# An attention block with a mixture of experts: Q and K projected with stationary weights, and items in another order

## The edit

Q and K are projected per head with the weights stationary and four batch rows (half of the batch) moving, 512 columns a matmul, so that they come out with the head's dimension on partitions. The weights' columns are reordered so that a pair's two members lie 64 partitions apart, and the rotation multiplies across partitions, with tables transposed once at the start. The transposes of rotated heads fall away. V is projected for two groups at once, 256 columns a matmul. The items run by pairs of groups and half batches. Projections are pieces of their own in a ring of four PSUM banks, made up to seven steps ahead; five steps of pieces alone stand before the first item, and the step from scores to the transposes of the probabilities is one instead of two. h is split once into hi and lo parts for all rows, not once per item. The weights come in chunks of 512 columns in a ring of four raw buffers. The rows of the first half are done at step 58, and so polynomial, routing and expert tiles of that half stand among the last steps of attention. All loops are unrolled. Cut to its core:

```diff
+def group(m):
+    return 2 * (m // 16) + (m // 4) % 2
+def batch(m):
+    return 4 * ((m // 8) % 2) + m % 4
...
+def done_at(b):
+    return (55 if b < HB else 59) + b
...
+def pieces_at(n):
+    found = []
+    if 57 <= n <= 60:
+        found.append(("H", n - 57, 0))
+    if 0 <= n + 5 < ITEMS:
+        found.append(("Q", (n + 5) // 4, (n + 5) % 4))
+    for ahead, odd in ((5, 0), (3, 1)):
+        if (n + ahead) % 8 == 0 and 0 <= (n + ahead) // 8 < NG:
+            found.append(("K", 2 * ((n + ahead) // 8) + odd, 0))
+    if (n + 1) % 8 < 4 and 0 <= (n + 1) // 8 < NG:
+        found.append(("V", (n + 1) // 8, (n + 1) % 8))
+    return found
...
+RING = 4
...
+UPS_AT = {60: (0,), 61: (1,), 62: (2,), 63: (3,), 64: (4, 5), 65: (6, 7), 68: (8, 9)}
+DOWNS_AT = {66: (0, 1), 67: (2, 3)}
...
+            def rope(kind, x_, r):
+                i, q = NUMBER[kind, x_, r], ROPES[kind, x_, r] % 2
+                dve.wait_ge(s_piece, i + 1)
+                if ROPES[kind, x_, r] > 1:
+                    dve.wait_ge(s_qk, ROPES[kind, x_, r] - 1)
+                from_ = lambda lo, hi: psum[lo:hi, i % RING * 512:(i % RING + 1) * 512].rearrange("p (b t) -> p b t", b=4)
+                to = lambda t, lo, hi: t[lo:hi, q * C:(q + 1) * C].rearrange("p (b t) -> p b t", b=4)
+                over = lambda t, lo, hi: t[lo:hi].unsqueeze(1).to_broadcast([hi - lo, 4, P])
+                dve.tensor_tensor(to(rot_c, 0, P), from_(0, P), over(cos_of[kind], 0, P), ALU.mult)
+                dve.tensor_tensor(to(rot_s, 0, 64), from_(64, P), over(sin_of[kind], 64, P), ALU.mult)
+                dve.tensor_tensor(to(rot_s, 64, P), from_(0, 64), over(sin_of[kind], 0, 64), ALU.mult).then_inc(s_free, 1)
...
+            for n in range(FIRST, LAST):
...
+                if live(n - 2):
+                    dve.wait_ge(s_oT_hi, n - 1)
+                    dve.tensor_tensor(oT_lo[:], bank(PV_BANK), oT_hi[:].bitcast(F32), ALU.subtract).then_inc(s_oT_lo, 1)
+                if live(n - 1):
+                    dve.wait_ge(s_pT_hi, n)
+                    dve.tensor_tensor(pT_lo[:], bank(PT_BANK), pT_hi[:].bitcast(F32), ALU.subtract).then_inc(s_pT_lo, 1)
...
+                late = []
+                for p, (kind, x_, r) in enumerate(pieces_at(n - 1)):
+                    if kind == "H":
+                        continue
+                    if kind == "V":
+                        i = NUMBER[kind, x_, r]
+                        at = slice(r * 2 * P, (r + 1) * 2 * P)
+                        if live(n) and not late:
+                            invert(n)
+                            late.append(n)
+                        dve.wait_ge(s_v_hi, 4 * x_ + r + 1)
+                        dve.tensor_tensor(V_lo[:, at], bank(i % RING, 0, 2 * P), V_hi[:, at].bitcast(F32),
+                                          ALU.subtract).then_inc(s_free, 1)
+                        continue
+                    if kind == "K" and live(n) and not late:
+                        invert(n)
+                        late.append(n)
+                    rope(kind, x_, r)
+                if live(n) and not late:
+                    invert(n)
+                for r in rows_done(n - 2):
+                    h2T_evacuate(r)
+                for r in rows_done(n - 1):
+                    odd_half(r)
...
+            def rope_add(kind, x_, r):
+                i = ROPES[kind, x_, r]
+                q = i % 2 * C
+                pool.wait_ge(s_free, NUMBER[kind, x_, r] + 1)
+                if kind == "Q" and x_ > 1:
+                    pool.wait_ge(s_S, 4 * (x_ - 1))
+                if kind == "K" and x_ > 2:
+                    pool.wait_ge(s_S, 4 * (x_ - 2))
+                if i == 0:
+                    pool.wait_ge(s_cond, 8)
+                pool.tensor_tensor(rotated(kind, x_, r), rot_c[:, q:q + C], rot_s[:, q:q + C], ALU.add).then_inc(s_qk, 1)
...
+            for n in range(FIRST, LAST):
+                for j in UPS_AT.get(n - 1, ()):
+                    expert_lo(j)
+                for i, c in enumerate(CHUNKS):
+                    if c[0] == n:
+                        split_lo(i)
+                ropes = [p for p in pieces_at(n - 1) if p[0] in "QK"]
+                for p in ropes[:1]:
+                    rope_add(*p)
+                if live(n):
+                    q = n % 2
+                    pool.wait_ge(s_inv, n + 1)
+                    v = probs[:].rearrange("p (r s) -> p r s", r=REP)
+                    pool.tensor_tensor(v, v, row_inv[:, q * REP:(q + 1) * REP].unsqueeze(2).to_broadcast([P, REP, P]),
+                                       ALU.mult).then_inc(s_probs, 1)
+                for p in ropes[1:]:
+                    rope_add(*p)
+                for r in rows_done(n):
+                    even_half(r)
+            for j in range(8, 12):
+                expert_lo(j)
...
-            def transposes(m, u):
-                pe.wait_ge(s_qk, m + 1)
-                for r in range(HEADS):
-                    to = bank(T_BANK, r * P, (r + 1) * P) if r < REP else bank(KV_BANK, KT_AT, KT_AT + P)
-                    ins = pe.transpose(to, qk[:, r * P:(r + 1) * P], ident[:])
-                ins.then_inc(s_T, 1)
-            def project(n, u):
-                pe.wait_ge(s_hs_lo, n + 1)
-                pe.wait_ge(s_wa_lo, (n >> 3) * 4 + 4)
-                q = u % 2 * C
-                half = ((n >> 3) & 1) * (4 * WA)
-                h = [(hs_hi[:, q + k * P:q + (k + 1) * P], hs_lo[:, q + k * P:q + (k + 1) * P]) for k in range(KT)]
-                three(bank(Q_BANK), [(*h[k], wa_hi[:, bass.ds(half + k * WA, C)], wa_lo[:, bass.ds(half + k * WA, C)])
-                                     for k in range(KT)])
-                reached(pe, s_qkT, n)
-                three(bank(KV_BANK, 0, 2 * P),
-                      [(*h[k], wa_hi[:, bass.ds(half + k * WA + C, 2 * P)],
-                        wa_lo[:, bass.ds(half + k * WA + C, 2 * P)]) for k in range(KT)]).then_inc(s_qkv, 1)
...
+            def project(kind, c, r):
+                g, half = 2 * (c // 4) + c % 2, c // 2 % 2
+                i, slot = NUMBER[kind, c, r], slot_of(kind, 2 * (c // 4) + c % 2, r)
+                pe.wait_ge(s_hT, 4 * half + 4)
+                pe.wait_ge(s_lo, CHUNK[kind, g, r] + 1)
+                if i >= RING:
+                    pe.wait_ge(s_free, i - RING + 1)
+                three(bank(i % RING), [(*weights(slot, k * P, (k + 1) * P), *h_half(k, half))
+                                       for k in range(KT)]).then_inc(s_piece, 1)
+            def project_v(u, j):
+                i, b = NUMBER["V", u, j], 4 * (u % 2) + j
+                pe.wait_ge(s_lo, CHUNK["V", u // 2, 1] + 1)
+                if i >= RING:
+                    pe.wait_ge(s_free, i - RING + 1)
+                at = lambda k: slice(k * B * P + b * P, k * B * P + (b + 1) * P)
+                three(bank(i % RING, 0, 2 * P),
+                      [(hT_hi[:, at(k)], hT_lo[:, at(k)], *weights(10 + k // 2, k % 2 * 2 * P, (k % 2 + 1) * 2 * P))
+                       for k in range(KT)]).then_inc(s_piece, 1)
...
+            for n in range(FIRST, LAST):
+                if live(n - 1):
+                    probs_transposes(n - 1)
+                if live(n):
+                    scores(n)
+                for kind, x_, r in pieces_at(n):
+                    if kind == "V":
+                        project_v(x_, r)
+                    elif kind == "H":
+                        h2_transposes(x_)
+                        pe.sem_inc(s_piece, 1)
+                    else:
+                        project(kind, x_, r)
...
+                if live(n - 2):
+                    output(n - 2)
+                if live(n - 1):
+                    values(n - 1)
+                for j in DOWNS_AT.get(n, ()):
+                    down(j)
...
```

More of the change, by code:

```diff
@@ L67, in steps @@
[L67 to L75, removed]
+HB = B // 2
+FIRST, LAST = -5, 69
+def group(m):
+    return 2 * (m // 16) + (m // 4) % 2
+def batch(m):
+    return 4 * ((m // 8) % 2) + m % 4
+def live(m):
+    return 0 <= m < ITEMS
+def done_at(b):
+    return (55 if b < HB else 59) + b
@@ new lines, with slot_of @@
+UP_STEPS = ((52, 53, 54, 55), (56, 57, 57, 58), (59, 59, 60, 61))
+DOWN_STEPS = ((62, 62, 63, 63), (66, 66, 67, 67), (69, 69, 69, 69))
+CHUNKS = sorted([c for p in range(NG // 2) for c in pair_chunks(p)]
+                + [(UP_STEPS[e][k], "U", e, k) for e in range(NE) for k in range(KT)]
+                + [(DOWN_STEPS[e][k], "D", e, k) for e in range(NE) for k in range(KT)], key=lambda c: c[0])
+CHUNK = {c[1:]: i for i, c in enumerate(CHUNKS)}
+RAW = 4
+def slot_of(kind, which, part):
+    if kind == "Q":
+        return which % 2 * REP + part
+    if kind == "K":
+        return 8 + which % 2
+    if kind == "V":
+        return 10 + part
+    if kind == "O":
+        return 12 + which % 2 * REP + part
+    return (UP_SLOTS if kind == "U" else DOWN_SLOTS)[which][part]
@@ new lines, in raw_of, with raw_cols, split_view @@
```

(222 more changed lines are left out.)

847 lines of the change are left out of this document (360 added, 487 removed).

## The computation

```python
def reference(x, itok, coeffs, W, b, lora_As, lora_Bs, Wq, Wk, Wv, Wo, bo, gate_w, gate_b, w1, b1, w2, b2):
    # x: (8, 128, 512) f32; 32 query heads in 8 groups, head size 128; 3 experts
    h = x @ W.T + b + 2.0 * (x @ lora_As[itok]) @ lora_Bs[itok]
    q, k, v = h @ Wq, h @ Wk, h @ Wv               # 4096, 1024, 1024 columns
    q, k = rope(q), rope(k)                        # neighbouring columns are rotated as pairs
    x = x + softmax(causal(q @ k.T / sqrt(128))) @ v @ Wo + bo
    h2 = polynomial(coeffs, x)                     # degree 7
    r = mean(abs(h2[:, 38:])) / (mean(abs(h2[:, :38])) + 1e-8)     # per batch row
    score = softmax(concat(h2, r) @ gate_w + gate_b)
    # the first token of a batch row picks its two experts; every token weighs them
    return x + sum(weight * expert(h2) for the two picked)         # expert: act(h2 @ w1 + b1) @ w2 + b2
```

## Where the time went without the edit

| what | value |
|---|---|
| time, median of 3 runs | 829.41 us (828.68 to 829.69) |
| span of the profiled execution | 823.7 us |
| busy share: TensorE, VectorE, ScalarE, GpSimd | 96%, 63%, 47%, 47% |
| TensorE busy in 0 to 52 us, in 52 to 640 us, in 640 to 823 us | 40.86 us, 584.59 us, 169.34 us |
| idle before h2's transposes, in all | 7.3 us in 5 waits |
| idle before the probabilities' transposes, in all | 3.9 us in 5 waits |
| ScalarE's copy to pT_hi, mean, 300 to 500 us | 586 ns |
| granted TensorE clock, mean of 640 to 700 us; elsewhere | 0.91; 1.00 |

### Its profile

The page is one execution under the profiler, slowest core; times in us unless marked ns, Lnnn a source line. Parts: engine busy times, 40 slices in busy tenths (PEclk is TensorE's granted clock), DMA queues, the critical chain, the costliest instruction groups (busy, mean ns, idle before and its releaser), DMA issues.

```text
span 823.7 us, 15091 instructions
## 1 busy us (share of the span) xinstructions
PE 794.8 (96%) x4367; PEld 676.5 (82%) x4367; DVE 519.1 (63%) x819; ACT 384.9 (47%) x1092; POOL 385.0 (47%) x282
## 2 busy tenths in 40 slices
PE   6989999999999999999999999999999878999998
PEld 4777888888888888888888888888887656788886
DVE  3436666666666666666666666666669899463334
ACT  3345455544455545445545445544467774322310
POOL 2385444444444444444444444444446889434520
PEclk9999999999999999999999999999999989999999
DMA  7822100111111110111111101111010011100002
GB/s 237 255 57 76 33 32 32 44 39 32 32 32 35 41 32 32 32 32 32 42 41 32 32 32 32 44 25 26 26 27 14 25 52 39 40 13 14 26 4 99
DMA packets 28585, 37.52 MB, mean 46 GB/s; under 512 B 4288, under 2 KB 13008, under 8 KB 28560
## 3 DMA queue, kind: packets, MB, share of 16 engines
q1 hardware_dynamic: 26944, 34.56, 14.1%
q10 hardware_dynamic: 1184, 1.59, 0.6%
q0 software_dynamic: 432, 1.06, 0.4%
HBM read 35.09 MB, written 2.10 MB: 45 GB/s over the span
## 4 chain that ended last, share of the span: by engine, by line
PE 84%; DVE 7%; SPq 3%; POOL 2%; DMA 1%; ACT 1%; issue 1%; POOLq 0%; DVEq 0%
PE psum L891 23%; PE psum L893 23%; PE psum L892 23%; PE psum L985 6%; PE psum L951 4%; PE psum L974 3%; DMA raw_a<-in_L_attn_Wv 1%; DVE h L695 1%; DVE h L686 1%; DVE h L688 1%; SPq L324 1%; DVE h L685 1%; POOL even L855 1%; POOL even L859 0%; POOL even L857 0%
## 5 line engine op out<-in xcount | busy, mean ns | idle before, releaser
L836 POOL TENSOR_TENSOR qk<-rot_c,rot_s 128x640 f32<-128x640 f32 x64 | 100.7, 1574 | 210.1 <-DVE rot_s L652 210.1
L477 ACT ACTIVATE probs<-probs,neg_max 128x128 f32<-128x128 f32 x256 | 99.7, 391 | 178.4 <-DVE neg_max L668 178.4
L891 PE MATMUL psum<-wa_hi,hs_hi 128*128 (+2 forms) x512 | 178.1, 348 | 0.1
L893 PE MATMUL psum<-wa_hi,hs_lo 128*128 (+2 forms) x512 | 172.0, 336 | 0.0
L892 PE MATMUL psum<-wa_lo,hs_hi 128*128 (+2 forms) x512 | 171.6, 335 | 0.0
L826 POOL TENSOR_TENSOR probs<-probs,row_inv 128x512 f32<-128x512 f32 x64 | 67.5, 1054 | 114.3 <-DVE row_inv L619 114.2
L891 PE MATMUL psum<-wo_hi,oT_hi 128*128 (+1 forms) x256 | 106.4, 416 | 0.0
L891 PEld LDWEIGHTS psum<-wa_hi,hs_hi 128*128 128x128 f32 x512 | 96.3, 188 | 11.1 <-ACT qkT L439 0.5
L893 PEld LDWEIGHTS psum<-wa_hi,hs_lo 128*128 128x128 f32 x512 | 96.1, 188 | 11.2
L892 PEld LDWEIGHTS psum<-wa_lo,hs_hi 128*128 128x128 f32 x512 | 96.4, 188 | 10.8
L893 PE MATMUL psum<-wo_hi,oT_lo 128*128 (+1 forms) x256 | 101.7, 397 | 0.0
(11 more groups left out here) (147 smaller groups left out, 1625.4 us busy)
## 6 DMA issues: line engine op xcount, KB each, us to landing
raw_a<-in_L_attn_Wq SPq DMA_DIRECT2D x32, 256.0 KB
raw_o<-in_L_attn_Wo SPq DMA_DIRECT2D x32, 256.0 KB, 2.5
raw_a<-in_L_ffn_w SPq DMA_DIRECT2D x12, 256.0 KB
raw_o<-in_L_ffn_w SPq DMA_DIRECT2D x12, 256.0 KB, 2.6
raw_a<-in_L_attn_Wk SPq DMA_DIRECT2D x32, 64.0 KB
raw_a<-in_L_attn_Wv SPq DMA_DIRECT2D x32, 64.0 KB
acc<-in_x SPq DMA_DIRECT2D x4, 512.0 KB, 6.5
out<-acc SPq DMA_DIRECT2D x8, 256.0 KB, 2.0
```

Source lines behind the costliest of these rows:

```text
L477: ins = act.activation(probs[:, r * P:(r + 1) * P], probs[:, r * P:(r + 1) * P], ACT.Exp, bias=neg_max[:, col:col + 1], accum_out=row_sum[ ...
L836: pool.tensor_tensor(qk[:], rot_c[:], rot_s[:], ALU.add).then_inc(s_qk, 1)
L891: pe.matmul(to, s_h, m_h, start=first and i == 0, stop=False)
L893: ins = pe.matmul(to, s_l, m_h, start=False, stop=last and i == len(pairs) - 1)
```

## On the chip

New time over old: 1.0076, so slower.

The changed kernel took 835.46 us (833.25 to 836.45, 4 runs) against 829.45 us: a ratio of 1.0076, 95% interval 1.0061 to 1.0091. It is slower by 6.0 us, where 23 us less was forecast. The profiled execution took 834.92 us, its span is 833.2 us.

A forecast was written before the change was run, and what follows sets the result against it. The prediction took TensorE to bound the kernel in the long middle, 52 to 640 us. It summed 829.4 - 29 + 11 + 5 - 5 = 811 us, taken to 806 us by the refill; range 790 to 824 us in 8 cases of 10.

The forecast's parts named there:

- removed work: TensorE, each item: the transposes of rotated heads fall away, 64 times 0.46 us, 29 us less.
- loss by the softmax loop: Steps projecting only Q: the loop between transposes of probabilities takes 8.3 us against 7.6 us of TensorE work, 11 us lost.
- term for the end: Attention's last steps: expert tiles and half the routing fill them; of 14 us idle there, 5 us come back.
- the refill behind them: TensorE after the transposes of rotated heads: 0.08 us a step saved, taking the forecast from 811 to 806 us.
- The start: Five steps of projections alone need twelve weight chunks, and the softmax loop fills with little beside it: 5 us lost.
- Its strongest way to be wrong: GpSimd's weight splits ahead of the rotation sum: loop 9.7 us, average step 9.9 us, kernel about 850 us; slower given 0.08.

## Review

### Why the prediction was wrong

It forecast 806 us for a kernel that took 835. Its account of the removed work was right, its loss by the softmax loop too large; its term for the end had the wrong sign and the wrong size, and that is the step that failed.

- Removed work. The forecast took 29 us for the transposes of rotated heads and 5 us for the refill behind them. In the middle an item takes 9.005 us instead of 9.513, 32 us over 64 items, and that is net of the small loss in the next point. Right.
- The lost step of lead (from scores to the transposes of the probabilities one step instead of two). It sized the loop through softmax at 8.3 us, and 11 us of loss in the steps that project only Q. The loop was the right one: in these steps TensorE does wait for the normalised probabilities. But from the transposes at 395.1 us to the end of GpSimd's normalisation at 402.9 us it takes 7.8 us. The forecast added up VectorE's difference of oT in the loop; it runs beside ScalarE's copy of pT (from 395.91 and 395.77 us). TensorE waits about 0.2 us in each of these steps, some 3 us over the kernel, not 11.
- The start. It took 5 us of loss from twelve weight chunks and an empty loop. Something of the empty loop is there: 3.7 us of waits in the first three items. What it did not count is larger: GpSimd added the output bias to all rows, 9.5 us in a row, ahead of the first rotation sum; rotation products have two buffers, so VectorE stopped for 9.7 us, the four banks filled up, and TensorE waited 4.8 us and then ran at the lower clock. With these additions moved behind the first item steps the kernel took 7.6 us less.
- The end, the step that failed. It expected 5 us back because expert tiles and half the routing fill attention's last steps. Instead TensorE's waits from 560 us on rose from 13 to 40 us. The forecast counted what TensorE has to do there and not what VectorE and ScalarE have to do, and it gave no cost to the single set of polynomial buffers. Its strongest way to be wrong, weight splits on GpSimd making the loop 9.7 us long, did not happen: steps with Q alone took 7.8 to 7.9 us.

The main cause of the slower time is the polynomial with one set of buffers where the kernel before had two. In attention's last steps ScalarE waited in its queue 5.3 us for the row before, the copy of attention's output waited behind it, and four steps took 16.0, 14.0, 11.1 and 16.4 us where those ahead of them took 8.9; behind attention the squares of the second half's rows waited up to 10.1 us. With two sets of buffers the kernel took 10.5 us less and was faster than the kernel before (0.9949 of its time); about half of that came in attention's last steps and the rest behind them.

Two other places cost nearly as much. TensorE waited 5.5 us for the second half's ranks at 740 us though fourteen tiles stand between their product and the first tile whose sum needs them; with the product six tiles later, 7.6 us came back. The bias additions at the start cost 7.6 us, as said. Each of the three edits alone brings the kernel to the time of the kernel before or just under it, and together they gave 807.9 us, 0.9746 of the time before. That this is near the forecast's 806 us is in part luck: some 8 of its 11 us for the loop were not lost, and 14 us more idle time than before are left.

With two sets of buffers VectorE's own work sets the first two of these four steps: with two of the polynomial's four operations left out of VectorE, besides the three edits, they fell from 13.4 and 13.5 to 10.5 us, and the time by another 11.6 us. That is not all a loss by the change, since the kernel before does the same operations and also ran its first rows' polynomial beside its last items, in steps of up to 12.3 us instead of 9.5.

The waits cost more than their length. Counted from the trace, matmuls that start further apart than usual (512 columns 0.43 us apart instead of 0.23) add up to about 17 us in the changed kernel and 5 us before: some 12 us of lower clock, most of it right behind waits. Idle time rose by 33.6 us besides, and the span by 9.5, so the rest of TensorE's work fell by about 36 us, near the 34 us forecast.

The span grew by 9.5 us and the time by 6.0, and the profiled execution of the kernel before explains most of the difference: in every execution for which both are recorded the time is 1.6 to 1.8 us longer than the span, so a run of its median time has a span of some 828 us, 4 us more than the profiled 823.7.

What stays open: the change also unrolled all loops, and no run separates that. None gives the loop its lost step of lead back either, so how much of the long steps beside the polynomial comes from the shorter lead is not shown. The share of the 16.4 us step is open too: with the first expert tile a step later it became 8.2 us and the kernel no faster, as later waits took the time back.

### What to carry to other kernels

Work moved under a bound engine's last steps must be counted on the engines that will carry it, in the order of their queues: an instruction that waits for a buffer holds up everything behind it, the bound engine's supplies too. Before a buffer is made single to save space, ask which queue will stand at it. A wait taken out of a chain is worth only what the next full engine leaves: with the second set of buffers the first two of the long steps fell only to 13.4 and 13.6 us, and VectorE was busy for 98% of them.

### What the runs showed of the hardware

VectorE's operations on two SBUF operands took about twice as long beside GpSimd, and GpSimd's took longer too. Alone, the polynomial's last addition took 0.69 us (583.79 us in the changed kernel). With two sets of buffers, rows of VectorE and of GpSimd from the same microseconds:

```profile
583.16 1.65 DVE L682 SCALAR_TENSOR_TENSOR h<-h,coef,acc 128x512 f32<-128x512 f32 x1
584.85 1.63 DVE L685 TENSOR_TENSOR h<-h,even 128x512 f32<-128x512 f32 x1
586.41 0.68 DVE L781 TENSOR_TENSOR acc<-psum,acc 128x512 f32<-128x512 f32 x1
```

```profile
582.54 1.72 POOL L896 TENSOR_TENSOR hT_f<-hT_f,hT_f 128x512 f32<-128x512 f32 x1
584.35 1.59 POOL L898 TENSOR_TENSOR hT_f<-hT_f,hT_f 128x512 f32<-128x512 f32 x1
586.01 1.61 POOL L900 TENSOR_TENSOR hT_f<-hT_f,KT 128x512 f32<-128x512 f32 x1
```

The operation of 583.16 us ends 0.55 us after GpSimd's ends (584.26), the addition with one operand in PSUM takes 0.68 us though GpSimd runs. Over the whole run with two sets of buffers, the polynomial's operations on VectorE took 1.52 us in the mean where they ran beside GpSimd for nine tenths of their time or more (25 of them) and 0.69 to 0.75 us alone (three); GpSimd's took 1.59 to 1.74 us beside them and 1.28 to 1.32 alone. So letting both engines work on the polynomial at once gave part of the gain back: the first row's four operations on VectorE took 6.2 us, and 4.3 with one set of buffers, where GpSimd had ended before the last two.

The Trainium skill's page "SBUF — State Buffer", section "Who interferes with whom", says that the port pair which VectorE and GpSimd share is an exclusive lock, that a VectorE instruction with two SBUF inputs contends with a GpSimd instruction that reads SBUF, and that one with at most one SBUF input does not, outside the modes that use both ports. The trace agrees: 1.63 and 1.65 us against 0.69 alone in the first case, 0.68 us beside GpSimd in the second.

In the changed kernel, after TensorE's wait of 5.46 us from 740.3 us on, the matmuls of 512 columns started 0.43 us apart, until about 749.8 us, and 0.23 us apart from 750.2 us on: 1.2 GHz, then 2.4 GHz, with a granted clock of 0.66 in the stretch from 740 to 750 us.
